# Moving the W_O weight split and one V split to other steps of a head in a fused attention and feed-forward kernel

## The chip, the cores and the metric

One core of a Trainium2 chip runs the whole program. The metric is the device time of one execution in microseconds (us), as a median over runs.

The engines of the core have a queue each and run their instructions in order: PE (matmul, with weight loads as PEld), DVE (vector), ACT (scalar), POOL (GpSimd), and SP, which here only issues DMAs. They meet in semaphores alone.

## What is computed

```python
x  = L0_attn_x                      # (1, 2048, 256)
xn = layernorm(x)
k, q, v = W_K xn, W_Q xn, W_V xn    # 16 heads of 128
scores  = k_i . q_i, causal mask, softmax(scores / sqrt(128))
z_i     = attn_i v_i
attn    = W_O concat(z)             # 2048 -> 256
hidden  = silu(xn W1.T) * (xn W3.T) # 1024
ffn     = fwht(hidden) W2.T
out     = x + attn + ffn
```

All is float32. Each matmul of two float32 operands is made of three matmuls in a faster 32-bit format: an operand is split into `hi` (a rounded copy) and `lo` (what is left), and hi·hi, hi·lo and lo·hi are added (`mm3`, lines 838 to 842). So each operand of a matmul needs one copy to `hi`, made by ACT, and one subtraction for `lo`, made by DVE when the source is in PSUM and by POOL when it is in SBUF.

## The kernel before

After the layer norm, the feed-forward part and the values of all heads (about the first 283 us), the 16 heads run one after the other, as a software pipeline: `period(h)` exists once per engine, with eight steps `s` = 0 to 7, and what an engine does in a step is written out by hand. Heads 1 to 14 are a loop; head 0 and head 15 are written out, and a last `period` with `over=True` drains.

In step `s` of head `h`:

- PE computes the scores of two rows of tiles, a big one (row 15 - s) and a small one (row s), into five PSUM banks (`scores`); DVE takes their maxima, ACT the exponential into `raw`, DVE transposes 32x32 blocks, and SP sends `raw` to DRAM and brings it back in another order into `pt_lo`. This is P transposed.
- Two steps later ACT copies it to `pt_hi` (`p_to_hi`, L560), and POOL makes `pt_lo` out of it (`p_to_lo`, L375), in three pieces a step: two of the big row, one of the small row.
- PE multiplies P with V (`weighted_sum(h, z, part)`), one chunk `z` of 256 queries after another. The big chunks are cut in two parts, so z = 0 has its first part in step 4 and its second in step 5. Part 0 of z = 0 waits for two of the four V blocks (`v_lo_done`), part 1 for all four.
- ACT and DVE split the result z, and PE multiplies it with W_O (`output(h, z)`). The output of z = 0 comes in step 5, right after part 1 and the projection of a Q block, and it waits for `wo_split`, once per head.
- ACT scales the product and POOL adds it to `acc` (`add`, L366).

The weights and V of a head are split once per head: `wo_to_hi` (ACT, L512) and `split_o` (POOL, L360) make `wo_hi` and `wo_lo`; `v_to_hi` (ACT, L535) and `v_to_lo` (POOL, L380) split V in four blocks, at the steps of the table `V_AT = {0: [3], 3: [2], 4: [0, 1]}`: block 3 in step 0, block 2 in step 3, blocks 0 and 1 in step 4. They can't come earlier, since the V of the head before is still in use: block 2 waits for `v2_read`.

The order in step 3 on ACT before the change: output copies, `v_to_hi(h, 2)`, `z_to_hi`, the three exponentials, `kq_to_hi(K, 3)`, then the three `p_to_hi`. POOL in step 4: `v_to_lo(0)`, `v_to_lo(1)`, `split_o`, three `p_to_lo`, `add`; in step 5: three `p_to_lo`.

SP waits for `wo_split` before it loads W_O of the next head, in step 6.

Of the kernel before, what the change touches and what calls it, by code (L numbers as in the profile page):

```python
# [18 lines left out]
def attention_ffn_kernel(nc, x, w_heads, w_values, w1t, w3t, w2t, hadamard, out):  # L19
# [30 lines left out]
    def row_of(s, small):  # L50
        return s if small else TILES - 1 - s
# [30 lines left out]
    V_AT = {0: [3], 3: [2], 4: [0, 1]}  # L82
# [10 lines left out]
    with ExitStack() as ctx:  # L93
# [85 lines left out]
        def pt_row(t, j, first=0, last=4):  # L179

            b = (j % 2) * 4
            return pt_chunk(t, j // 2)[:, b + first:b + last, 0:j + 1, :]
# [35 lines left out]
        def wait(engine, semaphore, count):  # L218

            if not isinstance(count, int) or count > 0:  # L220
                engine.wait_ge(semaphore, count)
# [5 lines left out]
        def v_count(h, b):  # L227
            return QUARTERS * h + V_ITEMS.index(b) + 1

        def z_count(h, z):  # L230

            return CHUNKS * h + z + 1

        def piece_count(h, s, n):

            return 3 * (STEPS * h + s) + n + 1

        def step_before(h, s, back):
            return (h, s - back) if s >= back else (h - 1, s - back + STEPS)
# [85 lines left out]
        @block.gpsimd  # L325
        def _(pool):

            pool.memset(ident, 0.0).then_inc(const_ready, 1)
            pool.memset(ones[:, :], 1.0).then_inc(const_ready, 1)
            pool.wait_ge(const_ready, 2)  # L330
            pool.affine_select(out=ident, in_=ident, compare_op=ALU.not_equal, fill=1.0, base=0,
                               pattern=[[-1, P]], channel_multiplier=1).then_inc(const_ready, 1)


            pool.wait_ge(had_copied, 2)
            src, dst = w2_b, w2_a
            for r in range(3):
                w = D << r
                s = src.rearrange("p (g two w) -> p g two w", two=2, w=w)
                d = dst.rearrange("p (g two w) -> p g two w", two=2, w=w)  # L340
                if r:

                    pool.wait_ge(w2_summed, 2 * r)
                pool.tensor_tensor(d[:, :, 0, :], s[:, :, 0, :], s[:, :, 1, :], ALU.add).then_inc(w2_summed, 1)
                pool.tensor_tensor(d[:, :, 1, :], s[:, :, 0, :], s[:, :, 1, :], ALU.subtract
                                   ).then_inc(w2_summed, 1)
                src, dst = dst, src


            pool.wait_ge(w2_hi_done, 1)  # L350
            pool.tensor_tensor(w2_lo, w2_a, w2_hi.bitcast(F32), ALU.subtract).then_inc(w2_lo_done, 1)

            def split_qk(h):
                pool.wait_ge(wqk_hi_done, h + 1)
                pool.tensor_tensor(wqk_lo[:, :, :], w_raw[:, 0:2, :], wqk_hi[:, :, :].bitcast(F32), ALU.subtract  # L355
                                   ).then_inc(qk_split, 1)

            def split_o(h):
                pool.wait_ge(wo_hi_done, h + 1)
                pool.tensor_tensor(wo_lo[:, :], w_raw[:, 3, :], wo_hi[:, :].bitcast(F32), ALU.subtract  # L360
                                   ).then_inc(wo_split, 1)

            def add(h, z):
                c = Z_ORDER[z]
                pool.wait_ge(shared, z_count(h, z))
                pool.tensor_tensor(acc[:, 2 * c:2 * c + 2, :], share[:, z % 2, :, :],  # L366
                                   acc[:, 2 * c:2 * c + 2, :], ALU.add).then_inc(out_added, 1)

            def p_to_lo(h, s, n):

                j = row_of(s, n == 2)
                a, b = ((0, 2), (2, 4), (0, 4))[n]
                lo, hi = pt_row(pt_lo, j, a, b), pt_row(pt_hi, j, a, b)
                pool.wait_ge(pt_hi_done, piece_count(h, s, n))
                pool.tensor_tensor(lo, lo.bitcast(F32), hi.bitcast(F32), ALU.subtract).then_inc(pt_lo_done, 1)  # L375

            def v_to_lo(h, b):
                sl = slice(b * BANK, (b + 1) * BANK)
                pool.wait_ge(v_hi_done, v_count(h, b))
                pool.tensor_tensor(v_lo[:, sl], v_next[:, sl], v_hi[:, sl].bitcast(F32),  # L380
                                   ALU.subtract).then_inc(v_lo_done, 1)

            def period(h, first=False, more=True, over=False):

                for s in range(5 if over else STEPS):
                    if (s - 1) in O_BIG or s == 0:
                        back, z = O_BIG[(s - 1) % STEPS]
                        if s == 0:
                            back -= 1
                        if not (first and back) and not (over and not back):  # L390
                            add(h + back, z)
                    if s == 2 and more and not over:
                        split_qk(h + 1)
                    for b in [] if over else V_AT.get(s, []):
                        v_to_lo(h, b)
                    if s == 4 and not over:
                        split_o(h)
                    hh, ss = step_before(h, s, 2)
                    if not (first and s < 2) and not (over and s >= 2):
                        for n in range(3):  # L400
                            p_to_lo(hh, ss, n)

                    if s != 2 and s in O_SMALL or s == 3:
                        back, z = O_SMALL[2 if s == 3 else s]
                        if not (first and back) and not (over and not back):
                            add(h + back, z)

            pool.wait_ge(wv_loaded, 16)
            for k in range(KD):
                pool.tensor_tensor(wv_hi[k][:, :], wv_raw[:, k, :], ones[:, :].to_broadcast([P, HEADS_D]), ALU.mult  # L410
                                   ).then_inc(wv_hi_done, 1)
                pool.wait_ge(wv_hi_done, k + 1)
                pool.tensor_tensor(wv_lo[k][:, :], wv_raw[:, k, :], wv_hi[k][:, :].bitcast(F32), ALU.subtract
                                   ).then_inc(wv_lo_done, 1)
            split_qk(0)
            pool.wait_ge(ffn_added, PER_Q * QUARTERS + 1)
            pool.memset(mask[:, :], 0.0).then_inc(mask_ready, 1)
            pool.wait_ge(mask_ready, 1)
            pool.affine_select(out=mask[:, BANK - P:], in_=mask[:, BANK - P:], compare_op=ALU.is_ge,
                               fill=-1e10 * SCALE, base=0, pattern=[[-1, P]],  # L420
                               channel_multiplier=1).then_inc(mask_ready, 1)

            period(0, first=True)
            with pool.Fori(1, HEADS - 1) as h:
                period(h)
            period(HEADS - 1, more=False)
            period(HEADS, over=True)

        @block.scalar
        def _(act):  # L430
# [78 lines left out]
            def wo_to_hi(h):  # L509
                act.wait_ge(wo_loaded, 16 * h + 16)  # L510
                wait(act, wo_product, z_count(h - 1, 7))
                act.copy(wo_hi[:, :], w_raw[:, 3, :]).then_inc(wo_hi_done, 1)  # L512
# [12 lines left out]
            def v_to_hi(h, b):  # L525
                sl = slice(b * BANK, (b + 1) * BANK)
                act.wait_ge(v_moved, 16 * h + 16)

                if b == 3:
                    wait(act, z_product, z_count(h - 1, 2))  # L530
                elif b == 2:
                    wait(act, v2_read, h)
                elif b == 0:
                    wait(act, z_product, z_count(h - 1, 7))
                act.copy(v_hi[:, sl], v_next[:, sl]).then_inc(v_hi_done, 1)  # L535
# [43 lines left out]
            def period(h, first=False, more=True, over=False):  # L579
                def absent(back):  # L580
                    return first and back or over and not back

                for s in range(5 if over else STEPS):
                    if s in O_SMALL and not absent(O_SMALL[s][0]):
                        z_to_hi(h + O_SMALL[s][0], O_SMALL[s][1])
                    if (s - 1) in O_BIG or s == 0:
# [2 lines left out]
                            back -= 1  # L589
                        if not absent(back):  # L590
                            output(h + back, z)
                    if s == 3 and not over:
                        v_to_hi(h, 2)
                    if s in (1, 3) and not absent(O_BIG[s][0]):
                        z_to_hi(h + O_BIG[s][0], O_BIG[s][1])
                    if not over:
# [15 lines left out]
                    if s == 1 and more and not over:  # L612
                        qk_to_hi(h + 1)
                    if s == 4 and not over:

                        wo_to_hi(h)
                    if s == 3 and more and not over:
                        kq_to_hi(h, ("K", 3))
                    if s >= 5 and more and not over:
                        for item in ([("Q", 3)], [("Q", 0)], [("K", 1), ("K", 2)])[s - 5]:  # L620
                            kq_to_hi(h, item)
                    for b in [] if over or s == 3 else V_AT.get(s, []):
                        v_to_hi(h, b)
                    hh, ss = step_before(h, s, 2)
                    if not (first and s < 2) and not (over and s >= 2):
# [11 lines left out]
            with act.Fori(1, HEADS - 1) as h:  # L637
                period(h)
# [471 lines left out]
```

## Time and profile before

| | |
|---|---|
| median of 3 runs | 1450.78 us |
| lowest, highest | 1447.79, 1453.36 us |
| the profiled execution | 1447.79 us, its span 1445.9 us |
| PE busy | 1349.2 us, 93% |
| DVE, ACT, POOL busy | 957.3, 943.3, 970.2 us |
| mean granted TensorE clock | 0.985 |

The span runs from the first to the last instruction of the program; the execution's own time has 1.9 us around it. Each of the heads takes some 70.5 us, and the steady part of them lies between 356 and 1310 us.

### The profile page before, as it was taken

What the parts mean: (1) busy time and instruction counts of PE and PEld (TensorE: products, weight loads), DVE (VectorE), ACT (ScalarE), POOL (GpSimd) and SP (SyncE); (2) the same over time, 40 slices, a digit from 0 to 9 for tenths busy, and PEclk for the clock granted to TensorE, in tenths of its full rate; (3) what the DMA queues carried; (4) which work ended last, traced back from release to release, by engine and by line L of the source; (5) the groups of instructions that cost most, each with busy time, mean ns of one, the idle gap of its engine ahead of it and who ended that gap; (6) DMA issues with size and microseconds to landing.
All of it is one profiled execution on the core that took longest, in us unless ns stands there. A gap on an engine that the chain in (4) does not pass through costs nothing.

```text
span 1445.9 us, 26613 instructions
## 1 busy us (share of the span) xinstructions
PE 1349.2 (93%) x8104; PEld 1187.6 (82%) x8104; DVE 957.3 (66%) x2133; ACT 943.3 (65%) x1911; POOL 970.2 (67%) x628
## 2 busy tenths in 40 slices
PE   3899999979999999999999999999999999999985
PEld 2778888758888888888888888888888888888875
DVE  6743300277777777777777777777777777777760
ACT  3312244457777777777777778787777777777772
POOL 3410000056879787979797978787878797978785
PEclk8999999989999999999999999999999999999998
DMA  4100056579798889897988898889888888888884
GB/s 147 69 1 0 0 146 184 172 222 295 238 293 263 285 270 296 250 290 250 286 267 283 258 288 263 280 258 292 255 281 262 272 281 271 286 270 279 251 265 152
DMA packets 278459, 335.14 MB, mean 232 GB/s; under 512 B 62736, under 2 KB 251280, under 8 KB 273808
## 3 DMA queue, kind: packets, MB, share of 16 engines
q1 hardware_dynamic: 278416, 334.65, 73.7%
q8 instruction: 17, 0.28, 0.1%
q14 instruction: 26, 0.21, 0.0%
HBM read 173.08 MB, written 161.48 MB: 231 GB/s over the span
## 4 chain that ended last, share of the span: by engine, by line
POOL 39%; issue 24%; PE 20%; SPq 6%; DMA 5%; DVE 4%; ACT 2%; POOLq 1%; DVEq 0%; ACTq 0%
POOL pt_lo L375 27%; POOL acc L366 8%; PE ps L840 7%; PE ps L841 6%; PE ps L842 6%; SPq L277 5%; DMA scratch<-raw 3%; POOL v_lo L380 2%; POOL wqk_lo L355 1%; DVE k_lo L685 1%; DMA raw<-w3t 1%; DMA pt_lo<-scratch 1%; ACT raw L551 1%; DVE raw L782 1%; DVE had L772 1%
## 5 line engine op out<-in xcount | busy, mean ns | idle before, releaser
L375 POOL TENSOR_TENSOR pt_lo<-pt_lo,pt_hi 128x640 fp32r<-128x640 f32 (+11 forms) x384 | 661.5, 1752 | 141.2 <-ACT pt_hi L560 141.2
L551 ACT ACTIVATE raw<-ps,had 128x1024 f32<-128x1024 f32 (+7 forms) x384 | 329.1, 866 | 213.4 <-DVE had L775 204.9
L782 DVE STREAM_TRANSPOSE raw<-raw 128x2048 f32<-128x2048 f32 (+15 forms) x256 | 322.0, 1292 | 100.4 <-ACT raw L551 97.9
L840 PE MATMUL ps<-pt_hi,v_hi 128*128 128x256 f32 (+1 forms) x1152 | 326.3, 283 | 20.3 <-POOL pt_lo L375 14.1
L841 PE MATMUL ps<-pt_lo,v_hi 128*128 128x256 f32 (+1 forms) x1152 | 328.4, 285 | 0.0
L842 PE MATMUL ps<-pt_hi,v_lo 128*128 128x256 f32 (+1 forms) x1152 | 326.8, 284 | 0.0
L560 ACT CAST pt_hi<-pt_lo 128x640 fp32r<-128x640 f32 (+11 forms) x384 | 283.2, 818 | 20.7 <-DMA pt_lo<-scratch 20.4
L772 DVE TENSOR_REDUCE had<-ps 128x1 f32<-128x1024 f32 (+1 forms) x256 | 237.9, 949 | 55.4 <-PE ps L842 55.1
L840 PE MATMUL ps<-k_hi,q_hi 128*128 128x512 f32 (+3 forms) x640 | 238.9, 373 | 14.3 <-ACT raw L551 14.3
L840 PEld LDWEIGHTS ps<-pt_hi,v_hi 128*128 128x128 f32 x1152 | 219.5, 191 | 34.6 <-issue 20.8
L842 PE MATMUL ps<-k_hi,q_lo 128*128 128x512 f32 (+3 forms) x640 | 234.3, 366 | 0.0
L841 PE MATMUL ps<-k_lo,q_hi 128*128 128x512 f32 (+3 forms) x640 | 233.8, 365 | 0.0
L841 PEld LDWEIGHTS ps<-pt_lo,v_hi 128*128 128x128 f32 x1152 | 219.1, 190 | 2.2
L842 PEld LDWEIGHTS ps<-pt_hi,v_lo 128*128 128x128 f32 x1152 | 220.5, 191 | 0.0
L380 POOL TENSOR_TENSOR v_lo<-v_next,v_hi 128x512 fp32r<-128x512 f32 x64 | 82.5, 1299 | 170.8 <-ACT v_hi L535 170.8
L366 POOL TENSOR_TENSOR acc<-aux,acc 128x512 f32<-128x512 f32 x128 | 164.8, 1293 | 9.0 <-ACT aux L575 9.0
L840 PEld LDWEIGHTS ps<-k_hi,q_hi 128*128 128x128 f32 x640 | 121.5, 190 | 36.7 <-ACT raw L551 18.8
L842 PEld LDWEIGHTS ps<-k_hi,q_lo 128*128 128x128 f32 x640 | 121.3, 189 | 19.6
L841 PEld LDWEIGHTS ps<-k_lo,q_hi 128*128 128x128 f32 x640 | 121.6, 190 | 18.0
L786 DVE TENSOR_TENSOR z_lo<-ps,z_hi 128x256 fp32r<-128x256 f32 x128 | 54.2, 423 | 123.1 <-ACT z_hi L566 123.1
L767 DVE CUSTOM_DVE_ANT_0 ps<-ps,aux 128x512 f32<-128x512 f32 (+3 forms) x256 | 126.9, 496 | 0.0
L575 ACT ACTIVATE aux<-ps,had 128x256 f32<-128x256 f32 x256 | 108.9, 488 | 3.3 <-PE ps L842 3.3
(102 smaller groups left out, 2205.6 us busy)
## 6 DMA issues: line engine op xcount, KB each, us to landing
all_values<-raw SPq DMA_DIRECT2D x16, 1024.0 KB, 5.0
v_next<-all_values SPq DMA_DIRECT2D x16, 1024.0 KB, 5.5
scratch<-raw SPq DMA_DIRECT2D x64, 256.0 KB, 5.5
pt_lo<-scratch SPq DMA_DIRECT2D x16, 1024.0 KB, 5.2
scratch<-raw SPq DMA_DIRECT2D x64, 240.0 KB, 4.9
pt_lo<-scratch SPq DMA_DIRECT2D x16, 960.0 KB, 5.9
scratch<-raw SPq DMA_DIRECT2D x64, 224.0 KB, 5.2
pt_lo<-scratch SPq DMA_DIRECT2D x16, 896.0 KB, 4.8
```

Of the source, the lines that this page charges most:

```text
L366: pool.tensor_tensor(acc[:, 2 * c:2 * c + 2, :], share[:, z % 2, :, :], acc[:, 2 * c:2 * c + 2, :], ALU.add).then_inc(out_added, 1)
L375: pool.tensor_tensor(lo, lo.bitcast(F32), hi.bitcast(F32), ALU.subtract).then_inc(pt_lo_done, 1)
L380: pool.tensor_tensor(v_lo[:, sl], v_next[:, sl], v_hi[:, sl].bitcast(F32), ALU.subtract).then_inc(v_lo_done, 1)
L551: act.activation(to[:, first // P:(first + n) // P], ps[:, a * BANK:a * BANK + n].rearrange("p (i g k) -> p i g k", g=4, k=BLK), ACT.Exp, ...
L560: act.copy(pt_row(pt_hi, j, a, b), pt_row(pt_lo, j, a, b).bitcast(F32)).then_inc(pt_hi_done, 1)
L575: ins = act.activation(share[:, z % 2, t, :], ring_bank(("O", z))[:, t * D:(t + 1) * D], ACT.Copy, scale=row_rcp[:, j:j + 1])
L767: dve.tensor_tensor_reduce(out=scores, in0=scores, in1=mask[:, BANK - n:], scale=1.0, scalar=-3e38, op0=ALU.add, op1=ALU.max, accum_out=ba ...
L772: dve.tensor_reduce(bank_max[:, j, i:i + 1], scores, AX_X, ALU.max).then_inc(maxed, 1)
L782: dve.transpose(v, v).then_inc(blocked, 1)
L840: pe.matmul(dst, a[0], b[0], start=start, stop=False, skip_group_check=True)
L841: pe.matmul(dst, a[0], b[1], start=False, stop=False, skip_group_check=True)
L842: return pe.matmul(dst, a[1], b[0], start=False, stop=stop, skip_group_check=True)
```

## The change

Three edits, in the code of ACT and POOL:

- ACT: `v_to_hi(h, 2)` leaves its place at the front of step 3 (ahead of `z_to_hi`) and stands in the common place of `V_AT`, behind `kq_to_hi(K, 3)` and ahead of `p_to_hi`.
- POOL: `split_o(h)` leaves step 4, where it stood between `v_to_lo(1)` and the three `p_to_lo`, and stands at the head of step 5, ahead of the three `p_to_lo` of that step.
- An empty line goes.

Nothing is added or removed, and the waits of each instruction stay what they were.

```diff
@@ POOL period @@
                     if s == 2 and more and not over:
                         split_qk(h + 1)
+                    if s == 5:
+                        split_o(h)
                     for b in [] if over else V_AT.get(s, []):
                         v_to_lo(h, b)
-                    if s == 4 and not over:
-                        split_o(h)
                     hh, ss = step_before(h, s, 2)
@@ ACT period @@
                             output(h + back, z)
-                    if s == 3 and not over:
-                        v_to_hi(h, 2)
                     if s in (1, 3) and not absent(O_BIG[s][0]):
                         z_to_hi(h + O_BIG[s][0], O_BIG[s][1])
...
                     if s == 4 and not over:
-
                         wo_to_hi(h)
...
-                    for b in [] if over or s == 3 else V_AT.get(s, []):
+                    for b in [] if over else V_AT.get(s, []):
                         v_to_hi(h, b)
```

## Rows read from the trace of the kernel before

**Rows 1.** The page, part 4: the chain that ended last, by engine.

```profile
POOL 39%; issue 24%; PE 20%; SPq 6%; DMA 5%; DVE 4%; ACT 2%; POOLq 1%; DVEq 0%; ACTq 0%
```

**Rows 2.** Busy time of each engine in the steady heads (clock, DMA share, GB/s last).

```profile
356.00:1310.00 954.00, 924.34 (x5834) 825.48 (x5834) 728.47 (x1674) 719.16 (x1489) 786.76 (x513) 1.00 0.86 273
```

**Rows 3.** Who PE waited for, same stretch: us in total, times, longest.

```profile
PE ps L840 <- DVE z_lo L786: 9.3, 14, 0.7
PE ps L840 <- POOL pt_lo L375: 8.2, 10, 1.7
PE ps L840 <- ACT raw L551: 7.0, 14, 0.7
```

**Rows 4.** POOL in order of time, steps 4 and 5 of head 6, and head 14.

```profile
745.96 2.55 POOL L380 TENSOR_TENSOR v_lo<-v_next,v_hi 128x512 fp32r<-128x512 f32 x2 [1.04 <-ACT v_hi L535]
748.45 0.74 POOL L360 TENSOR_TENSOR wo_lo<-w_raw,wo_hi 128x256 fp32r<-128x256 f32 x1
749.14 5.18 POOL L375 TENSOR_TENSOR pt_lo<-pt_lo,pt_hi 128x896 fp32r<-128x896 f32 x3
754.28 1.30 POOL L366 TENSOR_TENSOR acc<-aux,acc 128x512 f32<-128x512 f32 x1
755.55 5.16 POOL L375 TENSOR_TENSOR pt_lo<-pt_lo,pt_hi 128x832 fp32r<-128x832 f32 x3
...
1319.91 1.29 POOL L366 TENSOR_TENSOR acc<-aux,acc 128x512 f32<-128x512 f32 x1
```

**Rows 5.** PE in order of time, step 5 of head 6, and head 14.

```profile
748.56 0.39 PE L840 MATMUL ps<-pt_hi,v_hi 128*128 128x256 f32 x1 [0.48 <-POOL v_lo L380]
...
752.99 0.28 PE L840 MATMUL ps<-wo_hi,z_hi 128*128 128x256 f32 x1
...
1318.58 0.28 PE L840 MATMUL ps<-wo_hi,z_hi 128*128 128x256 f32 x1
```

**Rows 6.** PE's weight loads in order of time, step 6 of head 6.

```profile
759.58 0.19 PEld L840 LDWEIGHTS ps<-pt_hi,v_hi 128*128 128x128 f32 x1 [0.39 <-issue]
```

**Rows 7.** POOL in order of time, step 4 of head 0 and of head 15.

```profile
322.13 5.18 POOL L375 TENSOR_TENSOR pt_lo<-pt_lo,pt_hi 128x896 fp32r<-128x896 f32 x3
...
1390.71 1.32 POOL L366 TENSOR_TENSOR acc<-aux,acc 128x512 f32<-128x512 f32 x1
```

**Rows 8.** PE in order of time, output of z = 0 in heads 0 and 15.

```profile
328.38 0.28 PE L840 MATMUL ps<-wo_hi,z_hi 128*128 128x256 f32 x1
...
1389.13 0.39 PE L840 MATMUL ps<-wo_hi,z_hi 128*128 128x256 f32 x1 [0.92 <-DVE z_lo L786]
...
1396.03 0.36 PE L840 MATMUL ps<-pt_hi,v_hi 128*128 128x256 f32 x1 [1.56 <-POOL pt_lo L375]
```

**Rows 9.** ACT in order of time, step 3 of head 7.

```profile
801.78 0.65 ACT L535 CAST v_hi<-v_next 128x512 fp32r<-128x512 f32 x1
...
805.96 0.60 ACT L501 ACTIVATE k_hi<-ps 128x512 fp32r<-128x512 f32 x1
806.83 2.20 ACT L560 CAST pt_hi<-pt_lo 128x960 fp32r<-128x960 f32 x3 [0.27 <-DMA pt_lo<-scratch]
```

**Rows 10.** POOL in order of time, step 3 of head 7.

```profile
805.94 1.30 POOL L380 TENSOR_TENSOR v_lo<-v_next,v_hi 128x512 fp32r<-128x512 f32 x1
807.91 5.16 POOL L375 TENSOR_TENSOR pt_lo<-pt_lo,pt_hi 128x960 fp32r<-128x960 f32 x3 [0.67 <-ACT pt_hi L560]
```

**Rows 11.** PE in order of time, first matmul of z = 0 in step 4 of head 7.

```profile
812.62 0.38 PE L840 MATMUL ps<-pt_hi,v_hi 128*128 128x256 f32 x1 [0.37 <-POOL pt_lo L375]
```

**Rows 12.** Busy time in stretches where PE idles or has idled (columns as in group 2).

```profile
49.10:51.10 2.00, 0.00 (x0) 0.02 (x1) 1.88 (x3) 0.00 (x0) 1.29 (x1) 1.00 0.00 0
51.10:56.00 4.90, 4.89 (x29) 4.36 (x30) 1.66 (x3) 1.10 (x2) 0.00 (x0) 1.00 0.92 331
299.80:302.60 2.80, 0.00 (x0) 0.00 (x0) 2.55 (x13) 1.17 (x3) 0.00 (x0) 1.00 1.04 367
302.85:306.20 3.35, 3.35 (x8) 2.62 (x9) 2.65 (x3) 3.35 (x8) 1.11 (x1) 0.50 0.74 181
```

## The prediction

> **What bounds the kernel now.** I began with the page's chain, because it names an engine: POOL holds 39% of it and PE 20% [rows 1]. That alone would make POOL the bound, so I checked it against busy time in the steady heads. There PE is busy 924.34 of 954 us, 97%, at a granted clock of 1.00 (its 2.4 GHz level), and POOL 786.76 us, 82% [rows 2]. An engine that idles 18% of the time is no bound by throughput; it stands in the chain because what it hands to PE is often handed over just in time. What PE waits for says so too: some 9 us for z_lo, 8 for pt_lo and 7 for exponentials, in 954 us [rows 3]. So PE is the bound, it works almost without a break, and it runs in order: whatever holds one of its matmuls back by t makes the head longer by t, unless one of the waits just listed gets shorter by it. The question for each edit is thus when its product is ready, and when PE comes to ask.
>
> **The split of W_O on POOL.** Nothing is added and nothing removed; one 0.74 us subtraction moves back past three p_to_lo and one add. Before, POOL makes the last two V blocks from 745.96, wo_lo from 748.45 to 749.19, the three p_to_lo until 754.32, the add until 755.58, then the pieces of step 5 [rows 4]. PE asks for wo_lo at its output of z = 0, at 752.99 [rows 5]: 3.8 us after it is ready, so the wait costs nothing now. After the change the same instructions run in the order V, p_to_lo, add, wo_lo. Their sum is the same, so wo_lo ends where the add ends now, at 755.58. POOL has no idle time between them that would close up: its pieces follow each other directly, and ACT's copies for them are done. From POOL's end to PE's start I take 0.05 us, as in the row where PE waits for V: the V blocks end at 745.96 + 2.55 = 748.51, PE starts at 748.56 [rows 4, 5]. So PE starts the output at 755.63 instead of 752.99, 2.64 us later.
>
> This is in the middle of PE's work, with no cover: before the output stands the Q projection, which is dense, and behind it, in PE's queue, are the small weighted sum, the scores of step 6, the next output and z = 2, which all could run and can't pass. The scores of step 6 feed DVE, ACT and the round trip through DRAM, so these move with PE. The distance is the same elsewhere: in head 14 the add ends at 1321.20 and the output starts at 1318.58, 2.62 us apart [rows 4, 5]; the 14 heads of the loop and just behind it (1 to 14) all look so.
>
> The first and last head differ. In head 0 there is no add at that place: the p_to_lo end at 322.13 + 5.18 = 327.31, with wo_lo before them, so afterwards wo_lo ends at 327.31 too, and PE asks at 328.38 [rows 7, 8]: cost 0. In head 15 the add ends at 1392.03 and PE asks at 1389.13, a delay of 2.95; but soon after PE waits 1.56 us for pt_lo at 1396.03, and that piece doesn't move [rows 7, 8], so z = 2 starts only 1.4 us later, while the scores move by the whole 2.95. I take 2.0.
>
> What is given back: in step 6 PE's weight load stood 0.39 us before z = 2, whose pt_lo piece is the second of step 5 [rows 6]. POOL's pieces of step 5 start at the same time as before (755.58 against 755.55), so a PE that comes 2.6 us later finds it done. Part of the 0.39 is the matmul's own pace; I credit 0.2. On the other side the first matmul after a wait takes 0.39 us where its kind takes 0.28 [rows 5]: +0.1. The waits for z_lo and exponentials I credit at nothing: they stand in steps 2, 3 and 7, behind work of DVE and ACT that starts from PE's scores, so they are shifted along. If all of them vanished, the credit would be (9.3 + 7.0) / 14 = 1.2 us a head [rows 3]; that is the lower end.
>
> POOL's other work gains 0.73 us of earliness in step 4. Nobody waits there. SP waits for wo_split in step 6 before it loads the next W_O; behind it stand the fetches of step 5 and the sends of step 6. SP reaches that point later than 755.6 (it first has to send step 5, whose transposes end around then), and the weights aren't needed for most of a head: 0.
>
> **The V block on ACT.** The copy moves behind kq_to_hi(K, 3). It leaves a place where ACT waits for DVE's maxima right after, so nothing is gained there. Behind its new place, p_to_hi of step 1 started at 806.83 after an idle 0.27 us for its DMA, and the K copy began 0.87 us before it [rows 9]. With a copy of 0.65 us, 0.5 of it not overlapped by its neighbours, in this place, p_to_hi starts about 0.14 late. POOL's v_lo of the block, at 805.94 before, now waits until about 807.15, ends 1.3 us later at 808.45, and pushes the p_to_lo from 807.91 by some 0.5 us [rows 10]. PE was waiting for the second of these (0.37 us, [rows 11]), so z = 0 starts up to 0.5 late. But a few matmuls later PE waits again, 0.48 us, for the V blocks of step 4, which ACT releases after 1.04 us of idle POOL [rows 4, 5]. That wait swallows all but ACT's own 0.14. I count +0.14 a head; ends 0 and 0.5.
>
> **Sum without the clock.** Per head 2.64 + 0.1 - 0.2 + 0.14 = 2.68; 14 heads 37.5; head 15 adds 2.0: 39.5 us.
>
> **The clock.** The new wait leaves PE idle for about 2.5 us (2.64 less what the last matmul still drains), 14 times. The trace has two neighbours: after an idle 2.0 us (49.10 to 51.10) the granted clock stayed at 1.00, after 2.8 us (299.80 to 302.60) it was 0.50 (1.2 GHz) for the next 3.35 us [rows 12]. During such a stretch PE does half the work: up to 3.35 x 0.5 = 1.7 us lost, 1.5 if it begins a little before the wait ends. The new wait lies between these two, a bit nearer to the one that was followed by the fall, and I see no reason why it should go the same way in each head. I take half of the heads: 7 x 1.5 = 10.5 us, with ends 0 and 14 x 1.7 = 23.8.
>
> The Trainium skill, "TensorE: Matmul & The Clock Gate", section "HAM oscillation", gives as its rule of thumb that only idle gaps longer than the one forecast here make the clock fall. By it the clock term is 0; the row with 2.8 us, shorter than that rule's gap as well, speaks against it.
>
> Together 1447.8 (the profiled execution's own time) + 39.5 + 10.5 = 1497.8. That execution was the fastest of three; the median is 3.0 above it, which would give 1500.8. I forecast 1499.
>
> **Rivals.**
> - Forecast: the stall, and the clock falls in part of the heads: 1499 (1491 to 1508). Chance 0.44.
> - The stall, and the clock never falls: 1448 to 1451 + 39.5, about 1489. For it: the 2.0 us row. Against it: the 2.8 us row. 0.23. The page's rule named above gives this one.
> - The stall, and the clock falls in every head: + 39.5 + 23.8, about 1512. 0.12.
> - The stall is given back in part, since DVE and ACT catch up while PE stands and PE's later waits shrink: per head 2.68 - 1.2 = 1.5, and less if waits in the tail go too: about 1.0 to 1.5 x 14 + 1, 1463 to 1472. For it: DVE and ACT are late to PE in steps 2 and 3. Against: in step 7 DVE waits for PE, so the lateness doesn't reach over from step 5. 0.13.
> - Not slower: POOL is the bound, as the chain suggests. Then what counts is that the pieces of step 4 come 0.73 us earlier in each head: 1449 - 16 x 0.73 = 1437. It decides only if PE comes to its output later than 755.6, that is 2.6 us later against POOL than the rows show. Against it is POOL's idle 18%. 0.04. The same with nothing gained, the delay just met by PE, within 0.5%: 0.04.
>
> A change of 0.5% (7 us) is about what a measurement of this kernel can tell from none. Faster 0.04, same 0.04, slower 0.92. The range reaches from below the rival without clock falls to the one with all: 1477 to 1514, which leaves out the given-back case and the two last, about 0.2.
>
> **What would show it.** In the profile after: PE waits for POOL wo_lo (L360) 15 times, about 2.5 us each in heads 1 to 14, a wait absent before; wo_lo ends where the add ended; a steady head takes 73 to 74.5 us instead of 70.5; PE's busy share in the heads falls to about 94%; the mean granted clock of 356 to 1310 us is below 1.00 if the clock term is real. Wrong if the wait for wo_lo is there but z_lo and exponential waits have shrunk (given back), if its length is far from 2.5 us (then the order on POOL isn't what I read), or if the clock row is 1.00 with the time above 1495 (then something else was late).

## The result and the profile after

The changed kernel takes 1503.07 us (median of 4, 1501.06 to 1504.47) against 1449.56 us before: a ratio of 1.0365, 95% interval 1.0338 to 1.0391. It is slower by some 53 us. The profiled execution took 1504.33 us, with a span of 1502.4.

First the page's chain of the changed kernel, and the steady heads in the view by stretches (PE, PEld, DVE, ACT, POOL busy, granted clock, DMA share, GB/s).

```profile
POOL 40%; issue 30%; PE 21%; DVE 3%; DMA 2%; ACT 2%; POOLq 1%; SPq 1%; DVEq 0%; ACTq 0%
```

```profile
356.00:1310.00 954.00, 893.74 (x5533) 797.26 (x5533) 692.29 (x1590) 685.64 (x1414) 746.04 (x488) 0.98 0.83 259
```

The chain looks much as before [rows 1] and would not have led to the cause. The stretch does: against [rows 2], PE lost 30.6 us of busy time, every other engine did less in the same 954 us, and the clock is no longer 1.00. So PE stands still more, and part of its busy time is work done at a lower clock. Who it waits for, in the same stretch of the changed kernel (us in total, times, longest):

```profile
PE ps L837 <- POOL wo_lo L360: 30.9, 13, 2.5
PE ps L837 <- POOL pt_lo L375: 12.2, 13, 1.7
PE ps L837 <- DVE z_lo L783: 9.1, 14, 0.7
PE ps L837 <- ACT raw L551: 6.6, 13, 0.7
```

The first row has no counterpart before; the wait for z_lo and for exponentials is what it was [rows 3], so nothing was given back there. The wait for pt_lo has grown, and the one for v_lo is gone from the list: that is the V edit, below. Before, the list had it:

```profile
PE ps L840 <- POOL v_lo L380: 2.9, 6, 0.7
```

POOL in steps 4 and 5 of head 6, changed kernel, and PE's output of z = 0 in the same head (in order of time; in brackets the idle time before and what ended it):

```profile
768.09 2.56 POOL L380 TENSOR_TENSOR v_lo<-v_next,v_hi 128x512 fp32r<-128x512 f32 x2 [0.56 <-ACT v_hi L535]
770.61 5.15 POOL L375 TENSOR_TENSOR pt_lo<-pt_lo,pt_hi 128x896 fp32r<-128x896 f32 x3
775.72 1.27 POOL L366 TENSOR_TENSOR acc<-aux,acc 128x512 f32<-128x512 f32 x1
776.95 0.73 POOL L360 TENSOR_TENSOR wo_lo<-w_raw,wo_hi 128x256 fp32r<-128x256 f32 x1
777.64 5.13 POOL L375 TENSOR_TENSOR pt_lo<-pt_lo,pt_hi 128x832 fp32r<-128x832 f32 x3
```

```profile
764.60 0.38 PE L837 MATMUL ps<-pt_hi,v_hi 128*128 128x256 f32 x1 [0.85 <-POOL pt_lo L375]
...
777.73 0.39 PE L837 MATMUL ps<-wo_hi,z_hi 128*128 128x256 f32 x1 [2.45 <-POOL wo_lo L360]
```

The order is the one read ahead [rows 4]: the two V blocks, three pieces, the add, then wo_lo, ending at 777.68. PE starts 0.05 us later, after 2.45 us of idleness.

Then the clock, in stretches of the changed kernel: two whole heads, measured from one output of z = 0 to the next, and the time around each one's wait.

```profile
702.99:777.73 74.74, 70.17 (x432) 62.47 (x433) 54.11 (x125) 53.38 (x112) 58.23 (x39) 0.98 0.83 259
852.49:925.66 73.17, 68.60 (x432) 61.21 (x432) 54.09 (x125) 53.37 (x112) 58.26 (x39) 1.00 0.85 265
775.30:777.70 2.40, 0.00 (x0) 0.00 (x0) 2.40 (x3) 2.40 (x6) 2.40 (x4) 1.00 0.47 127
777.75:779.40 1.65, 1.65 (x13) 1.65 (x14) 0.22 (x1) 0.57 (x3) 1.65 (x1) 1.00 0.89 302
779.45:782.80 3.35, 3.35 (x11) 2.76 (x10) 1.37 (x2) 1.05 (x3) 3.35 (x4) 0.50 0.77 231
850.00:852.40 2.40, 0.04 (x1) 0.00 (x0) 2.40 (x3) 2.40 (x5) 2.40 (x4) 1.00 0.86 254
852.50:860.00 7.50, 7.50 (x47) 6.85 (x48) 4.80 (x16) 4.10 (x10) 6.30 (x4) 1.00 0.89 269
```

The waits at 775 and at 850 are alike. After the first the clock goes to 0.50 for some 3.4 us, starting 1.7 us after PE resumed; after the second it stays at 1.00. The head with the fall is 74.74 us long, the one without 73.17: a fall costs 1.57 us. In heads 1 to 14, twelve such stretches, called falls from here on, occur in this execution. One of them, in head 1, begins ahead of the wait for wo_lo and follows another wait, 1.72 us for pt_lo; in heads 2 to 14, eleven follow the wait for wo_lo, and the heads 7 and 12 have none.

The two profiled executions differ by 56.5 us, and so does the time from head 0's output of z = 0 to head 15's (1117.3 us against 1060.8). Twelve falls at 1.57 us are 18.8 of it. The other 37.7 are lateness: 2.6 us in each of the last 14 of these 15 stretches (73.2 without a fall; before, 70.5 in most and 70.6 on average) and 1.6 in the first. What lies outside cancels: the output of z = 0 in head 0 is 2.0 us later, while from the one of head 15 to the end, the tail, it is 54.7 us against 56.8. Head 0's 2.0 us isn't the split's doing: in experiments 1 and 6, which leave the split in its place, that output is 2.6 and 1.3 us late.

### The profile page after: what moved, and what is told of

Same layout as the page of the kernel before. It is cut to its first block, busy times and chain, and to the rows that moved or that the text cites. A ratio compares the mean times of both kernels' runs of the same rounds, so it can differ in the third digit from the quotient of the medians.

```text
span 1502.4 us, 26613 instructions
## 1 busy us (share of the span) xinstructions
PE 1374.5 (91%) x8104; PEld 1209.0 (80%) x8104; DVE 954.7 (64%) x2133; ACT 945.7 (63%) x1911; POOL 969.5 (65%) x628
## 4 chain that ended last, share of the span: by engine, by line
POOL 40%; issue 30%; PE 21%; DVE 3%; DMA 2%; ACT 2%; POOLq 1%; SPq 1%; DVEq 0%; ACTq 0%
POOL pt_lo L375 27%; POOL acc L366 9%; PE ps L837 7%; PE ps L838 7%; PE ps L839 7%; POOL v_lo L380 2%; POOL wqk_lo L355 1%; DMA raw<-w3t 1%; DMA pt_lo<-scratch 1%; ACT raw L551 1%; DMA scratch<-raw 1%; DVE k_lo L682 1%; DVE raw L779 1%; DVE had L769 1%; DVE w_raw L647 0%
## 5 line engine op out<-in xcount | busy, mean ns | idle before, releaser
L838 PE MATMUL ps<-pt_lo,v_hi 128*128 128x256 f32 (+1 forms) x1152 | 332.1, 288 | 0.0
L839 PE MATMUL ps<-pt_hi,v_lo 128*128 128x256 f32 (+1 forms) x1152 | 330.7, 287 | 0.0
L837 PE MATMUL ps<-k_hi,q_hi 128*128 128x512 f32 (+3 forms) x640 | 245.8, 384 | 13.4 <-ACT raw L551 13.3
L838 PE MATMUL ps<-k_lo,q_hi 128*128 128x512 f32 (+3 forms) x640 | 239.6, 374 | 0.0
L839 PE MATMUL ps<-k_hi,q_lo 128*128 128x512 f32 (+3 forms) x640 | 239.2, 374 | 0.0
L839 PEld LDWEIGHTS ps<-pt_hi,v_lo 128*128 128x128 f32 x1152 | 224.3, 195 | 0.0
L837 PEld LDWEIGHTS ps<-k_hi,q_hi 128*128 128x128 f32 x640 | 126.2, 197 | 37.0 <-ACT raw L551 18.0
L839 PEld LDWEIGHTS ps<-k_hi,q_lo 128*128 128x128 f32 x640 | 125.0, 195 | 20.6
L838 PEld LDWEIGHTS ps<-k_lo,q_hi 128*128 128x128 f32 x640 | 125.9, 197 | 18.9
L837 PE MATMUL ps<-wo_hi,z_hi 128*128 128x256 f32 x256 | 80.0, 312 | 60.9 <-POOL wo_lo L360 37.3
```

The source lines that it names most:

```text
L837: pe.matmul(dst, a[0], b[0], start=start, stop=False, skip_group_check=True)
L838: pe.matmul(dst, a[0], b[1], start=False, stop=False, skip_group_check=True)
L839: return pe.matmul(dst, a[1], b[0], start=False, stop=stop, skip_group_check=True)
```

## Experiments

**1. The V block alone.**

```diff
 # before, ACT period
-                    if s == 3 and not over:
-                        v_to_hi(h, 2)
...
-                    for b in [] if over or s == 3 else V_AT.get(s, []):
+                    for b in [] if over else V_AT.get(s, []):
```

> Only the V block's copy moves (behind the K copy on ACT in step 3); W_O's split stays in step 4. Theory: in each head the wait of z = 0 in step 4 for pt_lo grows by about 0.5 us, and the wait of its second part for v_lo shrinks by all but 0.14 us, so +0.14 a head, about +2 us (0.1%). Rival (the two waits add up instead of taking each other's place): +0.5 to 0.6 a head, about +8 us (0.6%).

Measured: 1449.67 us, ratio 1.0002 (0.9987 to 1.0018). Heads without a disturbance take 70.73 us against 70.50: +0.23. PE's first matmul of z = 0 in step 4 of head 6, before and in this kernel:

```profile
741.98 0.38 PE L840 MATMUL ps<-pt_hi,v_hi 128*128 128x256 f32 x1 [0.18 <-POOL pt_lo L375]
...
744.86 0.39 PE L838 MATMUL ps<-pt_hi,v_hi 128*128 128x256 f32 x1 [0.91 <-POOL pt_lo L375]
```

In this head the wait for pt_lo has gone from 0.18 to 0.91, and the 0.48 us wait for v_lo behind it [rows 5] no longer shows: together 0.66 before and 0.91 now, +0.25. The one wait took the place of the other. The whole effect, some 3 us, lies at the edge of what the medians leave open (1.9 us faster to 2.6 slower); its size is read from the heads alone. The rival's +8 us is outside the interval.

**2. The split of W_O alone.**

```diff
 # before, POOL period
+                    if s == 5:
+                        split_o(h)
                     for b in [] if over else V_AT.get(s, []):
                         v_to_lo(h, b)
-                    if s == 4 and not over:
-                        split_o(h)
```

> Only W_O's split moves to step 5; the V block stays. Theory: nearly all of the change is here: wait for wo_lo of about 2.5 us a head, 13 or 14 times, clock falls in most heads: +50 us (+47 to +54), that is the change's own +54 less about 2 for the V block, and a few more or fewer falls. Rival (the two edits make the stall together): clearly less than +40.

Measured: 1495.88 us, ratio 1.0311 (1.0281 to 1.0341), +47 us, at the lower edge of what I expected (47 to 54). Nearly all of the change is here. Heads of this kernel with and without a fall:

```profile
699.42:773.96 74.54, 70.16 (x432) 62.48 (x432) 54.08 (x125) 53.36 (x112) 58.23 (x39) 0.98 0.82 258
848.55:921.54 72.99, 68.61 (x433) 61.21 (x433) 54.06 (x125) 53.24 (x112) 58.28 (x39) 1.00 0.85 265
```

Without a fall 72.99: the split costs 2.5 us a head, the V block the other 0.2 (73.17 with both). Its profile has ten falls in heads 1 to 14 where the changed kernel has twelve. 14 x 0.2 + 2 x 1.57 = 5.9 us is the distance between the two kernels; measured it is 7.2.

**3. The split 1.3 us earlier, still behind the pieces.**

```diff
 # after, POOL period
-                    if s == 5:
-                        split_o(h)
...
                         for n in range(3):
                             p_to_lo(hh, ss, n)
+                    if s == 4 and not over:
+                        split_o(h)
```

> The changed kernel, but W_O's split stands in step 4 behind the three p_to_lo and ahead of the add, 1.3 us earlier. Theory: the wait for wo_lo shrinks from 2.5 to about 1.2 us of idle PE in each head; at that length the clock doesn't fall in the heads, granted clock 1.00 there. Time: before + 14 x (2.68 - 1.3) = 19, + 1 for the last head: +20 us, and a head of 71.9 us. Rival (the clock falls at that length too): a further 14 x 1.5 = 21 us, +41. Rival (the cost is the split being out of step 4, whatever its place): as the changed kernel, +54.

Measured: 1466.59 us, ratio 1.0111 (1.0081 to 1.0140), +18 us by the medians against the expected 20. POOL and PE in order of time in this kernel, and its steady heads:

```profile
765.25 0.72 POOL L360 TENSOR_TENSOR wo_lo<-w_raw,wo_hi 128x256 fp32r<-128x256 f32 x1
765.94 1.29 POOL L366 TENSOR_TENSOR acc<-aux,acc 128x512 f32<-128x512 f32 x1
```

```profile
766.03 0.39 PE L837 MATMUL ps<-wo_hi,z_hi 128*128 128x256 f32 x1 [1.22 <-POOL wo_lo L360]
```

```profile
356.00:1310.00 954.00, 907.87 (x5712) 810.74 (x5711) 713.48 (x1636) 705.60 (x1457) 768.26 (x502) 1.00 0.85 267
```

A head takes 71.94 us, as computed (71.9). The wait of 1.22 us is followed by no fall in heads 2 to 14: the one in head 1 again follows a wait of 1.71 us for pt_lo. Both rivals, +41 and +54, are ruled out: the cost goes with how late wo_lo ends, not with the split having left its old place.

**4. The wait filled with matmuls.** Everything is late as in the changed kernel, but PE has work in most of the wait.

```diff
 # after, PE output
                 if z == 0:
+                    for _ in range(8):
+                        pe.matmul(bank(ring_bank(("O", z))), wqk_hi[:, 0, 0:P], xt_hi[:, 0, 0:BANK],
+                                  start=True, stop=True, skip_group_check=True)
                     pe.wait_ge(wo_split, h + 1)
```

> The changed kernel, with eight matmuls of 512 columns, whose result is overwritten, put on PE just ahead of its wait for wo_lo (about 8 x 0.23 = 1.85 us of the 2.5 us of waiting). The wait for wo_lo stays, so the order and the delay of everything else stay. Theory: the clock doesn't fall in the heads any more, a head takes 73.2 us each time, and the time is the changed kernel's less its 11 to 12 falls at 1.6 us: 1485 us, +37 on before (16 x 0 in head 0, where the matmuls cost up to 1 us). Rival (the falls cost nothing, since other engines set the pace after the wait): 1503, or more by what the added matmuls cost.

Measured: 1486.0 us, ratio 1.0245 (1.0214 to 1.0275): 17 us faster than the changed kernel, by giving PE more to do. PE in order of time in this kernel, and its steady heads:

```profile
768.21 2.04 PE L1017 MATMUL ps<-xt_hi,wqk_hi 128*128 128x512 f32 x8
770.89 0.38 PE L837 MATMUL ps<-wo_hi,z_hi 128*128 128x256 f32 x1 [0.64 <-POOL wo_lo L360]
```

```profile
356.00:1310.00 954.00, 917.95 (x5734) 816.88 (x5734) 705.23 (x1624) 694.30 (x1431) 759.47 (x496) 1.00 0.84 264
```

0.64 us of idleness are left, no fall occurs in the heads, and each takes 73.2 us. This parts the two costs: 37 us for the lateness, 17 us for the clock. The time is the expected one, 1485, within 1 us.

**5. The split 2 us later.**

```diff
 # after, POOL period, step 5: behind the first piece instead of ahead of it
                         for n in range(3):
                             p_to_lo(hh, ss, n)
+                            if n == 0 and s == 5:
+                                split_o(h)
```

> The changed kernel, but W_O's split stands behind the first p_to_lo of step 5 too, 2.0 us later still. Theory: wait for wo_lo of 4.45 us of idle PE in each head; the clock falls in every head. A head of 73.2 + 2.0 = 75.2 without and 76.8 with a fall: over the 14 heads (2.7 + 2.0 + 1.6) x 14 = 88, the last about +3: +90 us, 1540. Rival (a part of the stall is given back by DVE and ACT catching up, more of it the longer it is): less than +1.6 us a head beyond the changed kernel after the clock's part is taken off.

Measured: 1552.77 us, ratio 1.0716 (1.0695 to 1.0737), +104 us where I expected 90. PE's waits in the steady heads of this kernel, and a stretch behind one of them:

```profile
PE ps L837 <- POOL wo_lo L360: 53.8, 12, 4.5
PE ps L837 <- POOL pt_lo L375: 10.4, 12, 0.9
PE ps L837 <- DVE z_lo L783: 8.0, 12, 0.7
PE ps L837 <- ACT raw L551: 6.1, 12, 0.7
```

```profile
798.50:805.00 6.50, 6.50 (x23) 5.82 (x24) 1.45 (x2) 1.12 (x3) 4.32 (x3) 0.50 0.44 135
```

The wait is 4.48 us, as computed, and the clock falls at every one of them, in most heads while PE still stands. I missed two things. In 10 of the 14 heads the clock stays at 0.50 for twice as long, here over the whole 6.5 us shown, so a head takes 76.6 to 78.2 us, 77.45 on average, where I had 76.8: 9 us in all. And head 0, which cost nothing in the changed kernel, now waits 4.57 us for wo_lo too. The other waits keep their size a head (8.0 us for z_lo in 12 heads, 9.1 in 14): nothing is given back there either.

**6. More work for PE, nothing late.** The eight matmuls of experiment 4 in the kernel before.

> The kernel before with the same eight extra matmuls ahead of the first output of each head, with nothing late. Theory (PE is the bound and nothing is given back): 8 x 0.232 = 1.86 us a head, less about 0.2 for the pt_lo wait behind it, 14 heads and some of the other two: +25 us. Rival (POOL or another engine is the bound): PE's work is added in parallel to the true chain and less than +8 us shows.

Measured: 1468.91 us, ratio 1.0138 (1.0118 to 1.0157), +20 us where I expected 25. An undisturbed head takes 72.15 us, +1.65 for 1.86 us of added matmuls, as expected. The tail is 3.2 us shorter than before, which I had not expected; why is not shown. So PE sets the pace in the heads: nearly all that is put on it shows. The rival, another engine as the bound, allowed 8.

**7 and 8. Two tries at a faster kernel.** PE's waits of the kernel before point to two orders: V blocks 0 and 1 come late in step 4, and z_lo late in step 3.

```diff
 # before, ACT period, step 4: V ahead of the output's copies (7 and 8)
+                    if s == 4 and not over:
+                        v_to_hi(h, 0)
+                        v_to_hi(h, 1)
                     if s in O_SMALL and not absent(O_SMALL[s][0]):
                         output(h + O_SMALL[s][0], O_SMALL[s][1])
...
-                    for b in [] if over or s == 3 else V_AT.get(s, []):
+                    for b in [] if over or s in (3, 4) else V_AT.get(s, []):
 # before, DVE period, step 3: z between the maxima (8 alone)
                         maxima(h, s, 0)
+                    if s == 3 and not absent(O_BIG[s][0]):
+                        z_to_lo(h + O_BIG[s][0], O_BIG[s][1])
+                    if not over:
                         maxima(h, s, 1)
...
-                    if s in O_BIG and not absent(O_BIG[s][0]):
+                    if s in O_BIG and s != 3 and not absent(O_BIG[s][0]):
```

> The kernel before, but ACT copies the V blocks 0 and 1 ahead of the output's two copies and W_O's copy in step 4, not behind them. Theory: they come 1.0 us or more earlier, POOL starts them right behind its adds, 0.9 us earlier, and PE's wait for v_lo (0.64 us of spacing a head) goes away: -0.6 x 15 = -9 us (0.6% faster). Rival (the output's copies, now 1.1 us later, hold back the PSUM bank that a projection needs): no gain, or a new wait for the copy.

> The kernel of the V blocks first, and in step 3 DVE splits z between the maxima of the big and of the small row, not behind both. Theory: PE's wait for z_lo in step 3 (0.8 us of spacing a head) shrinks by 0.8, so about -9 - 12 = -20 us (1.4% faster) against before. Rival (the small row's maxima and exponential, 0.4 us later, hold back ACT and then POOL, and the time comes back at the wait for pt_lo in step 4): -9, no more than the V blocks alone.

Measured: 1448.4 us, ratio 0.9991 (0.9973 to 1.0010), and 1448.7 us, 0.9992 (0.9978 to 1.0006). Neither differs from the kernel before: I expected 9 and 20 us less, and both expectations missed. In part the waits aimed at did go. PE's wait for v_lo is off the list in both; the one for z_lo is 6.6 us in 7 waits in experiment 8 against 9.3 in 14, though its longest is now 2.6 us. The shortest heads take 69.5 us (7) and 69.3 (8) against 70.5. But others take 70 to 74. Who waits for a DMA and for pt_lo in the steady heads, in 7, in 8, and ACT's line before (PE's wait for pt_lo was 8.2 us, [rows 3]):

```profile
PE ps L843 <- POOL pt_lo L375: 13.0, 11, 1.7
ACT pt_hi L560 <- DMA pt_lo<-scratch: 12.8, 11, 1.8
```

```profile
PE ps L846 <- POOL pt_lo L375: 18.5, 13, 1.7
ACT pt_hi L560 <- DMA pt_lo<-scratch: 17.0, 15, 2.7
```

```profile
ACT pt_hi L560 <- DMA pt_lo<-scratch: 7.6, 10, 1.8
```

The quicker heads run into the landing of pt_lo: ACT waits for the DMA, POOL for ACT, PE for POOL. Some of these waits, of 1.7 us, were followed by a fall of the clock as well (granted 0.99 over the steady heads). That the DMA now ends ACT's wait is shown; that it is late by bandwidth or by SP's order was not tried.

## Why the prediction held, step by step

**The bound.** Right: PE, not the POOL that leads the chain. Experiment 6 puts work on PE alone, and 89% of it shows in an undisturbed head (1.65 of 1.86 us).

**When wo_lo is ready.** Right. 2.64 us of delay and about 2.5 of idleness were forecast, 2.45 to 2.50 of idleness came in 13 of the 14 heads; experiment 3, with one instruction fewer in front, gives 1.22, and 5, with one more, 4.48. The three differ by the durations of the instructions passed, an add of 1.3 us and a p_to_lo of 2.0. Head 0 cost nothing by this, as read [rows 7, 8]. In head 1, forecast like the others, PE idled only 1.36 us for wo_lo; it had already stood 1.72 us at pt_lo.

**The V block.** The mechanism is as forecast, the wait for pt_lo swallowing the one for v_lo. The size is 0.23 us a head for 0.14.

**Nothing given back.** Right: waits for z_lo and exponentials kept their length a head in the changed kernel and in experiment 5. The sum without the clock, 2.68 a head, was 2.7 by the undisturbed heads. What other engines wait for did change, and it cost nothing: ACT's waits for `raw` to be sent to DRAM are 73.9 us in the steady stretch against 7.2, and a head is still longer only by what PE waits for wo_lo and the V edit's 0.2.

**Head 15.** +2.0 was forecast. PE's wait there is 3.94 us against 0.92, and the tail behind it is 2.0 us shorter than before: about 1.0 stays. The tail holds other falls of the clock too (15.4 us at half rate before, 22.0 after), so this term isn't settled to a microsecond.

**The clock.** This term was mis-sized: 7 falls at 1.5 us were taken, 12 at 1.57 came, 18.8 us for 10.5. Taking the middle between "never" and "always" was a choice without a row behind it. Nor could the two rows in [rows 12] decide it by their length: the 2.8 us gap began 0.5 us after another half-rate stretch (from 295.9 to 299.3) had ended, so it did not follow a long dense stretch at the full clock, and the 2.0 us gap, which left the clock at 1.00 before, was followed by a fall in the changed kernel (last section). That the clock is worth 17 us was shown by experiment 4.

The Trainium skill, "TensorE: Matmul & The Clock Gate", section "HAM oscillation", gives a rule of thumb by which a gap of this length leaves the clock alone. This trace does not agree: 11 of 13 waits of 2.45 us were followed by a fall.

**The sum.** For the profiled execution 1497.8 was forecast, and 1504.3 came: 8.3 more for the clock, 1.8 less for the lateness (37.7 for 39.5). The forecast median, 1499, is 4 us below the measured one. That it came so near is in part luck: the clock term was a guess between 0 and 23.8, and head 0's 2.0 us, which was not forecast, is offset by a tail 2.0 us shorter.

## What to carry to other kernels

When an order is written by hand on a queue that runs in order, an instruction's cost is not its length but the distance between when it ends and when its reader asks: read both from the trace, and move it only within that distance. Here a 0.74 us subtraction had 3.8 us of it, and a move by 6.4 us cost 2.5 a head, its falls of the clock apart. If PE has to wait, count the clock as a second price, and note that the chain of waits may name an engine that only passes the work on just in time.

## What the runs showed of the hardware

- Falls of the clock against the length of PE's recurring wait: 0.64 us and 1.22 us, none; 2.45 us, 11 of 13 heads in the changed kernel and 10 of 14 in experiment 2; 4.48 us, at every one. Single waits of 1.7 us were followed by a fall in some heads (head 1 of the changed kernel, three heads of experiment 7) and not in others.
- The same wait can go either way. The idle 2.0 us at 49.10 before left the clock at 1.00 [rows 12]; in the changed kernel PE stands 2.08 us at this place, up to 52.10, and then works at half rate:

```profile
52.45:55.80 3.35, 3.35 (x15) 3.08 (x14) 0.90 (x2) 0.00 (x0) 0.00 (x0) 0.50 0.85 303
```

- The half-rate stretch may begin well after PE resumed: 1.7 us after in head 6. It then takes its toll of work that had nothing to do with the wait.
- The falls come in an order. In heads 2 to 6 of the changed kernel they begin 0.5, 0.8, 1.1, 1.4 and 1.7 us after PE resumed, and head 7 has none; in heads 8 to 11 they begin 0.6, 0.8, 1.2 and 1.5 us after, and head 12 has none. In experiment 2 every third or fourth head is left out in the same way. This points to where the wait lies in time, not to its length, as what decides between like waits; no run was made to test it. The stretch behind head 2's wait, where PE resumed at 478.61:

```profile
479.10:482.40 3.30, 3.30 (x15) 3.01 (x14) 0.42 (x1) 1.16 (x4) 3.30 (x3) 0.50 0.55 223
```

- After 2.45 us of idleness the half-rate stretch was some 3.4 us long; with 4.48 us it was 6.8 us in 10 of 14 heads and 3.4 in the others.
- Work whose result is thrown away made the kernel 17 us faster, when put where PE waits anyway.
